# A folded attention product by split weights, and the first chunk of an expert phase in another order

**Profiler page.** One profiled execution on the slowest core, in us unless ns is written; L12 is line 12 of the kernel. 1 busy time (PEld: TensorE's weight loads), 2 busy tenths in 40 slices (PEclk: granted clock), 3 DMA queues, 4 the chain that ended last, 5 costly groups with the idle time before them and its releaser, 6 DMA issues. The chain is left out here.

```text
span 675.0 us, 11436 instructions
## 1 busy us (share of the span) xinstructions
PE 648.6 (96%) x4032; PEld 560.8 (83%) x4032; DVE 453.3 (67%) x1294; ACT 238.6 (35%) x513; POOL 111.1 (16%) x187
## 2 busy tenths in 40 slices
PE   3999999999998997999999999989999999999998
PEld 2778978889787897899998997877888878888787
DVE  5786766766657446877777768757675666756553
ACT  3433242332423223444444444433233332333321
POOL 2111010110105403312223212101010110101100
PEclk9999999999999999999999999999999999999999
DMA  7470000000002000000000000000000000000001
GB/s 240 155 222 2 1 0 0 0 0 0 0 0 72 24 1 0 2 1 1 1 1 1 1 1 1 1 1 1 32 1 32 0 31 31 0 32 0 32 1 64
DMA packets 16456, 16.67 MB, mean 25 GB/s; under 512 B 1696, under 2 KB 15904, under 8 KB 16416
## 3 DMA queue, kind: packets, MB, share of 16 engines
q1 hardware_dynamic: 14640, 13.78, 6.4%
q10 hardware_dynamic: 1776, 2.38, 1.0%
HBM read 11.96 MB, written 4.19 MB: 24 GB/s over the span
## 5 line engine op out<-in xcount | busy, mean ns | idle before, releaser
L466 DVE TENSOR_TENSOR moe_gu<-moe_sg,s 128x512 f32<-128x512 f32 x96 | 65.7, 685 | 89.8 <-PE s L566 50.7
L566 PE MATMUL s<-xt_hi,gu_hi 128*128 128x512 f32 x384 | 124.7, 406 | 0.8 <-PEq L776 0.8
L566 PE MATMUL s<-xt_lo,gu_hi 128*128 128x512 f32 x384 | 121.0, 396 | 0.0
L566 PE MATMUL s<-xt_hi,gu_lo 128*128 128x512 f32 x384 | 120.9, 396 | 0.0
L401 ACT ACTIVATE moe_h_hi<-moe_hid 128x512 fp32r<-128x512 f32 x96 | 60.7, 632 | 159.7 <-DVE moe_hid L472 158.8
L590 PE MATMUL q<-dn_hi,moe_h_hi 128*128 128x256 f32 x384 | 109.6, 285 | 1.4 <-DVE moe_h_lo L477 1.2
L590 PE MATMUL q<-dn_hi,moe_h_lo 128*128 128x256 f32 x384 | 107.3, 279 | 0.0
L590 PE MATMUL q<-dn_lo,moe_h_hi 128*128 128x256 f32 x384 | 107.1, 279 | 0.0
L566 PEld LDWEIGHTS s<-xt_lo,gu_hi 128*128 128x128 f32 x384 | 72.3, 188 | 17.7
L566 PEld LDWEIGHTS s<-xt_hi,gu_lo 128*128 128x128 f32 x384 | 72.3, 188 | 17.7
L566 PEld LDWEIGHTS s<-xt_hi,gu_hi 128*128 128x128 f32 x384 | 68.9, 189 | 16.5 <-issue 1.3
(11 more groups left out here) (140 smaller groups left out, 1068.4 us busy)
## 6 DMA issues: line engine op xcount, KB each, us to landing
x<-in_x SPq DMA_DIRECT2D x8, 512.0 KB, 3.6
out<-x SPq DMA_DIRECT2D x7, 512.0 KB, 2.9
moe_raw_gu<-in_wq SPq DMA_DIRECT2D x3, 512.0 KB, 7.6
moe_raw_gu<-in_proj SPq DMA_DIRECT2D x3, 512.0 KB, 5.0
moe_raw_gu<-in_w_gate ACTq DMA_DIRECT2D x2, 384.0 KB, 4.9
moe_raw_gu<-in_w_up ACTq DMA_DIRECT2D x2, 384.0 KB, 6.3
moe_raw_dn<-in_w_down ACTq DMA_DIRECT2D x1, 768.0 KB, 9.3
wq<-in_wq SPq DMA_DIRECT2D x1, 512.0 KB, 3.9
```

Source lines behind the costliest of these rows:

```text
L466: nc.vector.tensor_tensor(gu[:, fb % 2, :], sg[:, fb % 2, :], up_ps[fb % 2], ALU.mult).then_inc(gu_done, 1)
L566: last = nc.tensor.matmul(out, w[a][:, k, block_of], b[:, par, k, :], start=i == 0, stop=i == len(terms) - 1)
```

**Old kernel.**

| quantity | value |
|---|---|
| median time of 3 | 676.25 us |
| profiled execution, time | 676.83 us |
| profiled execution, span | 675.0 us |
| TensorE matmul busy | 648.6 us, 96% |
| VectorE busy | 453.3 us, 67% |
| ScalarE busy | 238.6 us, 35% |
| GpSimd busy | 111.1 us, 16% |
| granted TensorE clock, mean | 1.0 |

**Computes.**

```python
x = x + 0.5 * moe(layernorm(x))
x = x + attention(layernorm(x))
x = x + 0.5 * moe(layernorm(x))

# moe: 8 experts of 96 hidden features, two of them weighted per token
hidden = silu(einsum('bsd,efd->bsef', x, w_gate)) * einsum('bsd,efd->bsef', x, w_up)
out = einsum('bsef,edf,bse->bsd', hidden, w_down, weights)

# attention: 16 query heads of 128, 4 key/value heads, tiled 4 times; one softmax for all
Q = x @ WQ.T + bQ                      # 2048 wide
K = tile(x @ WK.T + bK); V = tile(x @ WV.T + bV)
attn = softmax(causal(Q @ K.T)) / sqrt(128)
out = (attn @ V) @ proj
```

**Patch.** Four things are changed.

- The fold works on high and low parts of its weights, three float32r matmuls for each product. The parts are put into buffers that the last chunk no longer uses. ScalarE makes the high parts around the last chunk, GpSimd the low parts behind the last token weights. GpSimd adds the repeats between its work for chunks 3 to 6 instead of behind all of them. The two bias products with one moving column are replaced by one product with 258 columns, whose row VectorE multiplies with the identity and sums into the column that is wanted; TensorE waits for that read before the last down products.
- In the first chunk the products start with their high parts, the first gate goes ahead of the router's product, the third hidden block goes ahead of the token weights' transposes, and the last transposes and the router's product of chunk 1 move.
- In all other chunks the token weights are transposed behind the second gate instead of behind the first up, and VectorE normalises the next chunk ahead of the first weighing.
- The low part of the down weights is made on GpSimd instead of VectorE, and the raw down weights lie where wq and proj are loaded afterwards, so those two loads wait for the split.

```diff
             raw_gu = sb("raw_gu", [P, KD, 2 * F])
-            raw_dn = sb("raw_dn", [P, FB, D])
+            raw_dn = fold.aw["raw_dn"]
+            fold.parts_in((h_hi, h_lo), (xt_hi, xt_lo))
...
-                    for n in ("wq", "wk", "wv", "proj", "bq", "bk", "bv"):
+                    for n in ("wk", "wv", "bq", "bk", "bv", "wq", "proj"):
+                        if n == "wq":
+                            sp.wait_ge(dn_split, 1)
...
+            def add_head_group(i, r):
+                total = load["attn"][("wq", "proj")[i]][0]
+                flat = total.rearrange("p g d -> p (g d)")
+                n = i * (R - 1) + r
+                pool.wait_ge(rep_in[i], 16 * (R - 1))
+                need(pool, folded, n)
+                nc.gpsimd.tensor_tensor(flat, flat, repeats[r], ALU.add).then_inc(folded, 1)
+
+            def add_biases():
+                bq = load["attn"]["bq"][0]
+                for r in range(1, R):
+                    need(pool, bq_folded, r - 1)
+                    nc.gpsimd.tensor_tensor(bq[:, 0, :], bq[:, 0, :], bq[:, r, :], ALU.add).then_inc(bq_folded, 1)
+
+            if load is None:
+                with pool.Fori(2, CHUNKS) as c:
+                    prep.rstd_of(pool, c)
+                    prep.token_weights(pool, c - 1, wb_made)
+            else:
+                for c in range(2, CHUNKS):
+                    prep.rstd_of(pool, c)
+                    if c == 2:
+                        _, raw, high, low_part = parts[UP_READY]
+                        pool.wait_ge(whigh, UP_READY + 1)
+                        nc.gpsimd.tensor_tensor(low_part, raw, as_f32(high), ALU.subtract).then_inc(dn_split, 1)
+                    prep.token_weights(pool, c - 1, wb_made)
+                    if c == 3:
+                        pool.wait_ge(att_in, 16 * 9)
+                        nc.gpsimd.tensor_copy(fold.aw["wk"][:, :, D], load["attn"]["bk"][0]).then_inc(wk_ready, 1)
+                        nc.gpsimd.memset(fold.aw["wk"][:, :, D + 1], 0.0).then_inc(wk_ready, 1)
+                        add_head_group(0, 0)
+                    elif c == 4:
+                        add_head_group(0, 1)
+                        add_head_group(0, 2)
+                    elif c == 5:
+                        add_head_group(1, 0)
+                        add_biases()
+                    elif c == 6:
+                        add_head_group(1, 1)
+                        add_head_group(1, 2)
             prep.token_weights(pool, CHUNKS - 1, wb_made)
             if load is not None:
-
-                pool.wait_ge(att_in, 16 * 9)
-                for i, total in enumerate((load["attn"]["wq"][0], load["attn"]["proj"][0])):
-                    flat = total.rearrange("p g d -> p (g d)")
-                    pool.wait_ge(rep_in[i], 16 * (R - 1))
-                    for r in range(R - 1):
-                        nc.gpsimd.tensor_tensor(flat, flat, repeats[r], ALU.add).then_inc(folded, 1)
-                        pool.wait_ge(folded, i * (R - 1) + r + 1)
-                bq = load["attn"]["bq"][0]
-                for r in range(1, R):
-                    nc.gpsimd.tensor_tensor(bq[:, 0, :], bq[:, 0, :], bq[:, r, :], ALU.add).then_inc(folded, 1)
-                    pool.wait_ge(folded, 2 * (R - 1) + r)
-
-                nc.gpsimd.tensor_copy(fold.aw["wk"][:, :, D], load["attn"]["bk"][0]).then_inc(folded, 1)
+                for n in ("proj", "wv", "bv", "bq", "wk", "wq"):
+                    fold.part_low(pool, n)
                 after.rstd_of(pool, 0)
...
+                if last and fold is not None:
+                    fold.part_high(act, "wv", [(att_in, 16 * 9), (up_made, FB * (CHUNKS - 1))])
+                    fold.part_high(act, "bv", [])
+                    fold.part_high(act, "bq", [(bq_folded, R - 1)])
+                    fold.part_high(act, "wk", [(wk_ready, 2), (dn_made, CT * (CHUNKS - 1))])
+                    fold.part_high(act, "wq", [(folded, R - 1)])
...
+                silu(0, 0)
                 prep.logits_out(act, 0, misc_ps)
-                silu(0, 0)
                 prep.pair_weights(act, 0)
                 silu(0, 1)
                 prep.xt_high(act, 1, 1, 0, early_ps)
+                silu(0, 2)
                 hi(0, 0, 0)
                 prep.xt_high(act, 1, 1, 1, misc_ps)
                 hi(0, 0, 1)
+                silu(0, 3)
                 weight_high(UP_READY)
-            chunk(0, 0, False, first=True)
+                prep.logits_out(act, 1, misc_ps)
+                hi(0, 0, 2)
+                hi(0, 0, 3)
+                silu(0, 4)
+                prep.pair_weights(act, 1)
+                hi(0, 0, 4)
+                silu(0, 5)
+                hi(0, 0, 5)
+            else:
+                chunk(0, 0, False, first=True)
...
+            if fold is not None:
+                fold.part_high(act, "proj", [(folded, 2 * (R - 1))])
...
-                weigh(c, 0)
                 if not first and not last:
                     prep.normalise(dve, c + 1)
                 elif first and not opened:
                     prep.xt_low(dve, c + 1, 1 - par, 0, misc_ps)
+                weigh(c, 0)
...
+                if opened:
+                    gate_up(c, 2)
+                    weigh(c, 2)
                 if not (isinstance(c, int) and c + 2 >= CHUNKS):
                     prep.statistics(dve, c + 2)
-                gate_up(c, 2)
-                weigh(c, 2)
+                if not opened:
+                    gate_up(c, 2)
+                    weigh(c, 2)
...
-                if opened:
-                    weight_low(UP_READY)
...
-            def product(out, block_of, par):
+            def product(out, block_of, par, waits=()):
                 terms = [(k, a, b) for a, b in split_terms("gu_hi", "gu_lo", xt_hi, xt_lo) for k in range(KD)]
                 for i, (k, a, b) in enumerate(terms):
+                    for sem_, value in dict(waits).get(i, ()):
+                        pe.wait_ge(sem_, value)
                     last = nc.tensor.matmul(out, w[a][:, k, block_of], b[:, par, k, :],
...
-                        pe.wait_ge(wlow, DN_READY)
+                        pe.wait_ge(dn_split, 1)
...
                 gate(c, par, fb)
+                if fb == 1:
+                    weight(c, par)
                 up(c, par, fb)
-                if fb == 0:
-                    weight(c, par)
...
-                pe.wait_ge(wlow, GATE_READY)
+                product(gate_ps[0], slice(0, P), 0, {
+                    0: [(whigh, GATE_READY), (prep.xt_hi_done, KD)], KD: [(prep.xt_lo_done, KD)],
+                    2 * KD: [(wlow, GATE_READY)]}).then_inc(gate_made, 1)
                 prep.logits(pe, 0, 0, misc_ps)
-                gate(0, 0, 0)
+                product(up_ps[0], slice(F, F + P), 0, {0: [(whigh, UP_READY)],
+                                                       2 * KD: [(wlow, UP_READY)]}).then_inc(up_made, 1)
                 prep.logits_by_token(pe, 0, misc_ps)
-                pe.wait_ge(wlow, UP_READY)
-                up(0, 0, 0)
                 gate(0, 0, 1)
                 pe.wait_ge(prep.xn_done, 2)
                 prep.transpose(1, 0, early_ps)
                 up(0, 0, 1)
+                gate(0, 0, 2)
+                up(0, 0, 2)
                 weight(0, 0)
-            chunk(0, 0, True, False)
+                pe.wait_ge(prep.gap_done, 1)
+                prep.transpose(1, 1, misc_ps)
+                gate(0, 0, 3)
+                up(0, 0, 3)
+                prep.logits(pe, 1, 1, misc_ps)
+                gate(0, 0, 4)
+                prep.logits_by_token(pe, 1, misc_ps)
+                up(0, 0, 4)
+                hidden(0, 0, 5)
...
-                pe.wait_ge(folded, 3 * (R - 1) + 1)
+                pe.wait_ge(dn_free, CT * (CHUNKS - 1) + 2)
...
+            if fold is not None:
+                pe.wait_ge(fold.row_read, 1)
...
+    def parts_in(self, h, xt):
+
+        for n, c0, c in (("wk", 0, self.VW), ("wq", NG * self.VW, D)):
+            self.parts[n] = tuple(t[:, 0, :, :].rearrange("p f n -> p (f n)")[:, c0:c0 + NG * c]
+                                  .rearrange("p (g d) -> p g d", g=NG) for t in h)
+        self.parts["wv"] = tuple(t[:, 0, :, :].rearrange("p k n -> p (k n)").rearrange("p (g d) -> p g d", g=NG) for t in xt)
...
+    def part_high(self, act, n, arrived):
+        for summed_or_loaded in arrived:
+            act.wait_ge(*summed_or_loaded)
+        hi = self.parts[n][0]
+        self.nc.scalar.activation(hi[:, :, :], self.raw(n), ACT.Copy).then_inc(self.part_hi[n], 1)
+
+    def part_low(self, pool, n):
+        hi, lo = self.parts[n]
+        pool.wait_ge(self.part_hi[n], 1)
+        self.nc.gpsimd.tensor_tensor(lo[:, :, :], self.raw(n), as_f32(hi[:, :, :]), ALU.subtract).then_inc(self.part_lo[n], 1)
 
     def pe(self, pe, used):
         def group(out, pairs):
                 last = self.nc.tensor.matmul(out, a, b, start=n == 0, stop=n == len(pairs) - 1)
             return last
 
```

(110 more changed lines are left out.)

**Outcome.** New time over old: 0.9955, so close to no change.

The changed kernel takes 674.11 us (673.44 to 674.81, 20 runs) against 676.43 us for the kernel before in the same number of runs. The ratio is 0.9955, with a 95% interval of 0.9943 to 0.9966: about 2.3 us less, where 6.0 were forecast. The profiled execution took 674.12 us, with a span of 672.3 us. The list of changes leaves one out: in every chunk VectorE now weighs the last hidden block ahead of the low part of the fifth, where it stood behind it.

The account below looks back on a forecast made before the run. TensorE, busy for 96% of the span, was taken to bound the kernel. Savings of 2.7 (fold), 2.4 (token-weight transposes) and 0.9 us (first chunk) sum to 6.0: 676.25 - 6.0 = 670.2 us, range 668.0 to 672.6 us.

Parts of the forecast that it names:

- The fold by split weights: Fold, 11.3 us before: 72 split matmuls take about 8.6 us, tokens ready just in time; saves 2.7 us.
- The first chunk: First router products: high-part products start some 0.9 us sooner, but VectorE's chain gets tighter; saves 0.9 us in all.
- The split of the down weights on GpSimd: On GpSimd between token weights and standard deviations: takes 3.8 us, counted only in the case for a slower kernel.
- The low parts of the fold's weights on GpSimd: Ahead of the fold: GpSimd should have them ready before it starts; no cost in the sum.
- The transposes of the token weights behind the second gate: Three chunks where they waited 2.5 us for the previous chunk's last hidden block: nearly all goes, 2.4 us.
- The rival: GpSimd's adds and split delay the deviations chunks wait on: 14 us lost, 684 us; chance of slower 0.03.

**Why the prediction was wrong.**

The missing time was lost in the first two chunks, to two causes of about the same size. The first is GpSimd's split of the down weights. That one instruction of 3.50 us held up a VectorE instruction of 0.17 us for 2.52 us, as both read two inputs from SBUF. The stretch from the first transposes of chunk 1's tokens to those of chunk 2 took 27.73 us in the changed kernel and 25.85 before; with the split taken off both engines it took 25.36, which gives back 2.37 us. The second is the new order of the first chunk. With the same long split on GpSimd the stretch took 25.95 us in the old order, 1.78 less than in the new one. With the split in six short GpSimd instructions it took 24.29 us in the old order and 26.70 in the new one, 2.41 less. (About 0.3 us of such a difference can come from a start at another time, as the rise of the clock moves it.) The change was to save 2.3 us up to the end of this stretch and lost 1.5: that is 3.8 us, and the rest of the kernel came out 0.5 us better than forecast.

Point by point:

- The fold by split weights was forecast to save 2.7 us, from 72 products 0.12 us apart and from the time at which VectorE has the normalised tokens. That was right, and a little small. It went from 11.34 to 8.38 us, and TensorE went on at 243.84 us, just behind the tokens (ready at 242.28 + 1.38 = 243.66 us).
- The first chunk was forecast to save 0.9 us, because products could start before the low parts are ready. This step failed. The waits it aimed at did shrink: the one ahead of the first products from 1.50 to 0.78 us, and the 0.37 us ahead of the second router product are gone. But the span up to the transposes of chunk 1's tokens fell by only 0.34 us, and even this can't be told from the rise of the clock, which moved the same point from 20.43 to 19.23 us among kernels with the same order. Behind it the new order cost the 1.8 to 2.4 us above. As the timeline shows it, the first weighing waits for token weights that are transposed one hidden block later (VectorE stood 2.67 us for them), and its chain then ends late at the start of chunk 1. The prediction said that the chain gets tighter and gave no price to it.
- The split of the down weights on GpSimd stood in no term of the sum. The prediction priced it at 3.8 us, and only as part of GpSimd's own chain; that it would hold up VectorE was put at nothing. It freed 2.0 us of VectorE's work and cost 2.35 us of standing. With the split back on VectorE the stretch took 26.03 us instead of 27.73, and the kernel 671.22 us instead of 674.11 (some of the latter difference is the clock, see the last section).
- The low parts of the fold's weights on GpSimd were counted as free if they are ready before the fold. They were ready, but the first of them, 2.39 us long, ran beside VectorE's last low part ahead of the last chunk's down products. It took 1.90 instead of 0.68 us, and TensorE stood 0.82 us for it. No run took this away.
- The transposes of the token weights behind the second gate were forecast to save 2.4 us in three chunks, as the place of the transposes was taken to be what the waits came from. The three waits (1.41, 0.56 and 0.49 us) are gone, but the place is not shown to be the reason for all of them. With the transposes back in the old place the kernel took 675.38 us, and the loss came from chunk 1, where a wait of 2.23 us came back; chunks 2 to 7 took 167.32 us in the old place and 167.45 in the new one. The 0.49 us, in the second expert phase, stayed away in that run too. It had kept another piece of the change: VectorE weighs the last hidden block ahead of the low part of the fifth, and so 0.4 us sooner. The 0.56 us, in the last chunk of the first phase, has two possible reasons that no run separates. One is this order. The other is GpSimd's three adds in a row, which held up the low part ahead of that weighing, as the next rows show. They also held up the next low part, on which TensorE stood 1.21 us. Spread over four chunks the adds still held up three low parts, which took 0.83, 1.62 and 1.62 us, but TensorE did not wait for these, and the stretch of chunks 2 to 7 was 0.9 us shorter.
- The rival was built on GpSimd, but on its own chain: that chunks would wait for token weights and deviations. In the changed kernel TensorE has no such wait; an instruction of VectorE waited for the SBUF inputs instead.
- The clock was not in the sum. In attention it fell in the changed kernel and not before (last section). Against the kernel before, attention lengthened by only 0.15 us (191.67 and 191.52), so this explains little of the miss; against the kernel with the split on VectorE, where it did not fall, it is 0.7 us.

The timeline of VectorE in the kernel before, while GpSimd added repeats from 206.69 us on:

```profile
205.13 0.68 DVE L477 TENSOR_TENSOR moe_h_lo<-moe_hid,moe_h_hi 128x512 fp32r<-128x512 f32 x1
...
208.21 1.44 DVE L477 TENSOR_TENSOR moe_h_lo<-moe_hid,moe_h_hi 128x512 fp32r<-128x512 f32 x1
...
211.42 0.69 DVE L466 TENSOR_TENSOR moe_gu<-moe_sg,s 128x512 f32<-128x512 f32 x1 [1.18 <-ACT moe_sg L397]
212.02 2.87 DVE L477 TENSOR_TENSOR moe_h_lo<-moe_hid,moe_h_hi 128x512 fp32r<-128x512 f32 x1
214.81 0.68 DVE L472 TENSOR_TENSOR moe_hid<-moe_gu,q 128x512 f32<-128x512 f32 x1
```

So the mechanism could be seen before the change. The low part reads two SBUF tensors and took 1.44 and 2.87 us where 0.68 is usual; the second ended at 214.89 us, 0.55 behind the end of GpSimd's adds at 206.69 + 7.65 = 214.34. The product and the weighing of the same size read one input from PSUM and took 0.69 and 0.68. The Trainium skill says the same on its page "SBUF — State Buffer", section "Who interferes with whom": a VectorE instruction with two SBUF inputs contends with a GpSimd instruction that reads SBUF, and whichever issues first keeps the shared ports for its whole instruction while the other is fully blocked. The traces agree: GpSimd's split of the down weights ended at 37.74 us and the small VectorE instruction that had come later at 37.76.

The second expert phase took 0.75 us less: 0.2 of it belong to the place of the transposes (225.4 us in the old place), and about 0.5 to the wait of 0.49 us that was gone without it.

What stays open: why attention, where the clock did not fall, took 190.94 us with the change and 191.52 before; how much of the last chunk's gain is due to the spread adds; and what the kernel would take in the old order with the split taken away.

**What to carry to other kernels.**

Before work is moved from VectorE to GpSimd, look at what runs beside it: every VectorE instruction with two SBUF inputs that fell into the span of one of GpSimd's long instructions here ended no sooner than that one, however small it was. Place the GpSimd work where VectorE reads PSUM or waits; cutting it in six lowered VectorE's loss from 2.35 to 1.3 us and did not remove it. In a trace, compare the mean with the shortest of a VectorE group (0.717 with 0.68 us here over 96 instances in the kernel before: two of them hid 2.9 us). Before products are moved ahead of a step, ask which engine's chain that step feeds.

**What the runs showed of the hardware.**

A held VectorE instruction is shown as long and busy, not as idle. Six low parts of 128x512 that a GpSimd instruction held up, over three kernels, took 0.83 to 2.87 us, and each ended 0.55 or 0.56 us behind GpSimd's instruction. So a low part loses the more, the longer GpSimd's instruction still has to run when it starts.

Not every GpSimd instruction holds VectorE up. In the changed kernel the power for the deviations ran on GpSimd from 33.25 us for 1.02 us by the profile, on 4 elements in a partition, and a low part of VectorE with two SBUF inputs that started at 33.38 us took its usual 0.69 us. VectorE's reductions, maxima and products with a PSUM input ran at their usual length beside the split.

The clock of TensorE is a term of its own. Windows of the changed kernel in attention's first microseconds (busy time of each engine in the window, and third from the end the granted clock, where 1.00 is 2.4 GHz):

```profile
254.00:256.00 2.00, 0.53 (x4) 0.53 (x5) 1.85 (x5) 1.08 (x2) 0.74 (x2) 1.00 0.00 0
256.00:258.00 2.00, 2.00 (x15) 2.00 (x15) 1.22 (x6) 0.42 (x1) 0.22 (x1) 0.71 0.00 0
258.00:260.00 2.00, 2.00 (x11) 1.92 (x10) 0.49 (x2) 0.84 (x2) 1.22 (x3) 0.50 0.00 0
260.00:262.00 2.00, 1.88 (x15) 1.51 (x13) 1.23 (x5) 0.69 (x2) 0.68 (x1) 0.94 0.00 0
```

TensorE had waited 2.14 us at the border of the phases, as before the change, and then ran from 256.8 to 260.2 us at 1.2 GHz. In the profiled execution with the split on VectorE the clock stayed at 2.4 GHz, and attention took 190.94 us instead of 191.67: the fall cost 0.7 us. It differs from run to run. All 20 runs of the changed kernel had a mean granted clock under 1 (0.995 or 0.997), and so had all 4 with the old order and six pieces (0.997). All 4 with the split on VectorE had 1.0, and so had 11 of the 13 runs of the kernel before beside them. The others are mixed: two of 4 with six pieces and two of 6 both with no split and with the old order and one split had 0.997, the rest 1.0 or 0.999. With no split those two took 672.2 us and the other four 669.76 to 670.3. The mean of a run tells only that the clock fell somewhere; where it fell is seen in the profiled executions alone. So a median of a few runs also holds how many of them had a fall, and the stretches of the traces say more than the medians. Why the fall comes in the one and not in the other was not tried.

The rise at the start varies as well, by over a microsecond of the first stretch. The windows print a granted clock of 1.00 from 9 us on, so it is seen only in the pairs of matmuls: they start 0.85 us apart in the first microseconds of every trace here and 0.47 later, and 0.86 is also their distance at chunk 1 in the kernel with the token weights behind the first up, where the window of 44 to 46 us shows a granted clock of 0.50, which is 1.2 GHz. The page "TensorE: Matmul & The Clock Gate" of the Trainium skill says, in its section "What's actually happening", that the throttled state is the default and activity releases it. The pairs at the start agree.
